# Column chunks of an alignment's accumulation skewed by one row instead of two

### What does this kernel compute?

```python
def _pairwise_euclidean(a, b):
    aa = jnp.sum(a * a, axis=-1)[:, None]
    bb = jnp.sum(b * b, axis=-1)[None, :]
    return jnp.sqrt(jnp.maximum(aa + bb - 2.0 * (a @ b.T), 0.0))

def _dtw_cost(D):
    row0 = jnp.cumsum(D[0])
    def row_step(prev_row, d_row):
        first = d_row[0] + prev_row[0]
        def col_step(left, inp):
            d_ij, up, diag = inp
            r = d_ij + jnp.minimum(jnp.minimum(up, left), diag)
            return (r, r)
        _, rest = lax.scan(col_step, first, (d_row[1:], prev_row[1:], prev_row[:-1]))
        ...
D = _pairwise_euclidean(small, large)     # 77 x 512
R = _dtw_cost(D)                          # 77 x 512, accumulated
i_idx, j_idx, valid = _backtrack(R, T_small, T_large)
expanded = jnp.zeros((T_large, d)).at[j_idx].add(small[i_idx] * valid[:, None])
```

### What does the change do?

DELAY becomes 1. Each lane then runs one row behind its left neighbour, STEPS is 84 instead of 91, the distances are placed one row further per lane, and the scan of step `at` waits for the shuffle of step `at - 1` rather than that of `at - 2`. The wait for lane c's distances stands before step c instead of step 2c. A lane's rows are finished one step after those of its left neighbour instead of two.

```diff
 NC = 8
 CW = S // NC
-DELAY = 2
+DELAY = 1
 LANES = 32
 STEPS = CTX + DELAY * (NC - 1)
```

### Where does the old version spend its time?

How to read it: one execution, slowest core, us unless ns; L and a number is a source line. 1 busy time by engine, 2 the same in 40 slices (tenths; PEclk the granted TensorE clock), 3 DMA queues, 4 the chain that set the end, 5 groups by cost and what they waited for, 6 DMA issues and landing times. The chain is left out here.

```text
span 676.5 us, 6740 instructions; the slowest of 8 cores (669.8 to 676.5 us)
## 1 busy us (share of the span) xinstructions
PE 394.8 (58%) x1485; PEld 237.0 (35%) x1486; DVE 501.4 (74%) x1326; ACT 275.3 (41%) x638; POOL 301.4 (45%) x169
## 2 busy tenths in 40 slices
PE   2289899496754158686868788685866420000322
PEld 1157678265423134352535353442532120000111
DVE  4368788378583597989798987989799369995655
ACT  1167766133223446473737555564835130000012
POOL 5302600160140088696977778786969410001000
PEclk9679899789695659697887969597888865555555
DMA  3495000000000334325070705234160000001000
GB/s 83 124 270 148 4 1 2 1 0 1 0 0 2 132 117 109 143 48 203 12 240 0 235 16 151 100 77 174 33 218 1 0 2 7 0 2 17 1 0 8
DMA packets 23898, 45.39 MB, mean 67 GB/s; under 512 B 7354, under 2 KB 13619, under 8 KB 23731
## 3 DMA queue, kind: packets, MB, share of 16 engines
q1 hardware_dynamic: 23219, 44.82, 21.9%
q10 hardware_dynamic: 640, 0.16, 0.2%
HBM read 42.49 MB, written 0.39 MB: 63 GB/s over the span
## 5 line engine op out<-in xcount | busy, mean ns | idle before, releaser
L1499 POOL TENSOR_TENSOR m_read<-m_state,m_c_rep 128x1024 f32<-128x1024 f32 x64 | 149.2, 2349 | 40.2 <-DVE m_state L1484 40.1
L1416 PE MATMUL bank<-m_read,ident 128*128 128x512 f32 x256 | 133.4, 666 | 47.4 <-POOL m_read L1499 47.4
L1464 POOL TENSOR_TENSOR m_inp<-m_u_kept,m_b_rep 128x1024 f32<-128x1024 f32 x40 | 93.3, 2349 | 44.6 <-DMA m_b_rep<-m_rows 32.1
L1445 ACT ACTIVATE bank<-bank,w_a 128x256 f32<-128x256 f32 x256 | 98.9, 449 | 11.6 <-DVE m_state L1484 11.1
L1484 DVE TENSOR_TENSOR_SCAN m_state<-bank,m_state,m_inp 128x256 f32<-128x256 f32 x128 | 85.1, 728 | 10.2 <-ACT bank L1445 9.2
L1484 DVE TENSOR_TENSOR_SCAN m_state<-bank,m_inp 128x256 f32<-128x256 f32 x128 | 77.6, 667 | 18.0 <-ACT bank L1445 17.2
L1416 PEld LDWEIGHTS bank<-m_read,ident 128*128 128x128 f32 x256 | 51.2, 208 | 111.7 <-POOL m_read L1499 62.8
L448 DVE TENSOR_REDUCE s_top<-bank 128x1 f32<-128x512 f32 x64 | 43.9, 685 | 14.5 <-PE bank L395 13.3
L529 ACT ACTIVATE s_prob<-bank,s_shift 128x512 f32<-128x512 f32 x64 | 43.9, 688 | 23.6 <-DVE s_shift L455 23.5
L1563 PE MATMUL bank<-m_h_t,w_taps 128*128 128x256 f32 x128 | 47.1, 546 | 5.2 <-ACT m_h_t L1598 5.2
L2077 PE MATMUL bank<-db_follow,db_below 77*77 77x512 f16 x2 | 1.3, 633 | 77.4 <-DVE db_follow L2020 75.4
(11 more groups left out here) (420 smaller groups left out, 746.0 us busy)
## 6 DMA issues: line engine op xcount, KB each, us to landing
m_b_rep<-m_rows SPq DMA_DIRECT2D x32, 512.0 KB, 10.4
m_c_rep<-m_rows SPq DMA_DIRECT2D x32, 512.0 KB, 10.6
w_taps<-in_mb_conv SPq DMA_DIRECT2D x1, 2048.0 KB
w_in_w<-in_mb_in SPq DMA_DIRECT2D x1, 1024.0 KB
s_k<-kparts SPq DMA_DIRECT2D x6, 128.0 KB
s_q<-qparts SPq DMA_DIRECT2D x6, 128.0 KB
w_out_w<-in_mb_out SPq DMA_DIRECT2D x1, 512.0 KB
w_xp_w<-in_mb_xp SPq DMA_DIRECT2D x1, 384.0 KB
```

What stands on the lines that cost most here:

```text
L1416: done = pe.matmul(self.chip.bank[:, SUM, :], self.chip.ident[:], m.read[:, q % READS, n].rearrange("p c t -> p (c t)"), start=(p == 0 and ...
L1445: last = a.activation(self.half(DECAY + at % DECAYS, c), m.step[:, c], ACT.Exp, scale=m.w.a[:, k // CHUNKS, c, n:n + 1])
L1464: return eng.tensor_tensor(lanes(m.inp[:, q % INPUTS]), u.unsqueeze(1).broadcast_to([P, PAIR, NCH, CH]), over_channels(m.b_rep, p), ALU.mult)
L1499: g.tensor_tensor(m.read[:, q % READS], lanes(m.state[:, p]), over_channels(m.c_rep, p), ALU.mult)\
```

### How fast was the old version?

| | before |
|---|---|
| time, median of 3 runs | 678.46 us (678.04 to 680.02) |
| the profiled execution's own time | 678.33 us |
| its span, slowest core | 676.5 us (cores: 669.8 to 676.5) |
| VectorE busy | 501.4 us (74%) |
| TensorE matmuls busy | 394.8 us (58%) |
| accumulation, first to last scan (core 6) | 558.0 to 614.5 us |
| scans: count, mean | 91, 340 ns |
| minima: count, mean | 91, 213 ns |
| shuffles: count, mean | 89, 139 ns |
| first instruction of the trace back | 622.78 us |

### What did the forecast say?

The prediction took the end to be set by when row 77 is done plus the whole hand-on DMA queue, about 16 us. Its terms, 5.3 + 0.5 - 0.3 = 5.5 us, gave 684.0 us, range 682.0 to 686.0.

### Faster or slower?

Run time went up by 1.4%.

| | before | with one row of skew |
|---|---|---|
| time, median of 4 runs each | 679.00 us (678.04 to 680.02) | 688.72 us (688.00 to 689.31) |
| ratio, with its 95% interval | | 1.0143 (1.0127 to 1.0160) |
| the profiled execution's own time | 678.33 us | 688.70 us |
| its span, slowest core | 676.5 us | 686.9 us (cores: 681.0 to 686.9) |
| steps of the accumulation | 91 | 84 |

The kernel became 9.7 us slower although it makes seven steps fewer. One step in the timeline of VectorE on the slowest core (core 0), after the change: start us, duration us, instruction.

What follows compares the result with a forecast made beforehand.

Steps and rivals of the forecast that it cites:

- What bounds the stage: Accumulation to trace back: the end is set by when row 77 is done plus the queue of 8 pairs, about 16 us.
- The removed steps bring nothing: Tail of the accumulation: the 7 removed steps, 4.4 us, hardly set the end.
- The price of the wait: Scan waiting for the shuffle just issued: about 0.07 us more per step, so row 77 comes 5.3 us later.
- The late distances: Lane 7's distances, needed near 562.9 at step 7, land by about 563.7: an estimated stall of 0.5 us.
- The gap in the queue: Hand-on DMAs after the accumulation: an issue queue filled without the first gap gives back about 0.3 us.

### Why was the prediction right in its direction and wrong in its size?

The main cause of the 9.7 us is a wait for the instruction just issued. With one row of skew every scan needs the shuffle that stands directly before it on VectorE, and the scan starts 0.24 us after that shuffle's start instead of 0.10 us. A step grows from 0.624 to 0.767 us, and the first lane's 77 rows are done 10.7 us later. This is shown by changing only that wait: with the skew left at two rows, and the scan made to wait for the shuffle just issued, the kernel took 689.07 us, ratio 1.0145 to before. With one row of skew and that dependence removed (the shuffle writes into a spare tile, and a scan waits only for the shuffle before the last) it took 679.14 us, ratio 1.0006.

- **What bounds the stage.** The prediction held that VectorE's chain sets when the first lane is done, and that from there a queue of 16 DMAs, handing rows back, sets the start of the trace back. Right: from the first of these DMAs to the trace back 16.7 us pass before, 17.2 after, 17.2 with the dependence removed and 16.9 with two rows of skew and the stricter wait (means of 8 cores), while the last scan started 8.3, 5.0, 4.0 and 10.6 us behind that DMA on the slowest cores.
- **The removed steps bring nothing.** Right. With the dependence removed, the kernel with 84 steps at the old period took as long as that with 91; the interval of the ratio is 0.9991 to 1.0021.
- **The price of the wait.** This is the step that failed: the term for the wait was about half of what it measured. The prediction took the shuffle's drawn end, added the 0.04 us seen between the minimum's end and the scan, and got 0.07 us per step, 5.3 us over 76 steps (by its own figures the scan comes at 590.98 and not 590.97, which is 0.08 us; that slip is small). The runs show the scan 0.24 us after the shuffle's start, 0.10 us behind its drawn end, so 0.143 us per step, 76 x 0.143 = 10.9 us, of which 10.7 are seen. The gap that was read at one kind of instruction was carried to another, whose release (the moment from which a waiting instruction can start) could not be read from the trace of before at all: there nobody waited for the shuffle. An honest range would have had to carry that price as its largest unknown.
- **The late distances.** The prediction added an estimated stall of 0.5 us for lane 7, though its own times, needed near 562.9 and landed by about 563.7, allow up to 0.8 us. In the changed kernel no such stall is seen: its scans 1 to 7 each come 0.80 us after the one before, each with one more wait in front of it than the later ones, which come 0.77 us apart. The one that needs lane 7 starts 5.6 us after the first and 2.8 us after that lane's DMA was issued. With the dependence removed, where that lane's turn came already after 5.3 us, its scan started 2.5 us after the DMA's issue, four steps were held up and the first hand-on DMA came 0.4 us later than before (mean of 8 cores). So the stall is real at the old period, and the slower step hid it.
- **The gap in the queue.** The prediction gave back 0.3 us because the first DMAs would follow without a gap. It had the wrong sign: the queue took 0.5 us more. This goes with the narrow skew and not with the slow step: the means were 17.2 us in all three kernels with one row of skew and 16.7 and 16.9 us in the two with two rows. It is also uneven: with the change it grew from between 16.4 and 16.6 us to between 17.5 and 17.8 us on cores 0, 2, 4 and 6, and went from between 16.7 and 17.3 us to between 16.7 and 17.0 us on the others. What in the DMAs makes it longer no run isolates.

The Trainium skill, Perfetto Trace Analysis, section Optimizing Scalar/DVE Operations, says that the write acknowledgement of a VectorE instruction overlaps with the next instruction. The trace of before agrees as far as it can show this, in neighbours that don't wait for each other: the shuffle starts 0.15 us after a minimum that is drawn with 0.21 us. The Trainium skill, VectorE: DVE Perf Modes, section The DRAIN you can't avoid, reports a measurement of eight copies that took the same time with a semaphore after each as with one at the end. This kernel shows another price for its small instructions: with a wait on the shuffle before it the scan came 0.24 us after the shuffle's start, and without one 0.10 us, and here the measurement decides.

### What carries over to other kernels?

A lag between producer and consumer on one engine can hide how late the producer's result is released, as the second row of skew did here. Shortening it must be priced by what the consumer will then wait for, and that price can't be read from a trace in which nobody waits: the drawn end of the shuffle came 0.10 us before the scan that waited for it could start. Where a consumer needs the results of two instructions that don't depend on each other, try the one with the slower release first: with the shuffle ahead of the minimum, and all else as in the changed kernel, it took 682.91 us, so the same one-row skew lost 4.4 us instead of 10. And before steps are cut from the end of a chain, look whether the work behind it starts with the last step or, as here with DMAs that queue from the first finished lane, long before it.

### What did the hardware show that was not expected?

The gap from an instruction's drawn end to the start of the one that waits for it differs by kind on VectorE: 0.04 us after the minimum (8x64), 0.03 to 0.04 us after the scan, but 0.10 us after the 32x1 shuffle. The shuffle is preceded by a mask load that is drawn with 0.00 us; whether that makes the difference was not tried.

Two stretches of the hand-on queue after the change, from the windows of core 0 (us, busy time of each engine, TensorE clock, busy share of the 16 DMA engines, GB/s):

```profile
621.00:623.00 2.00, 0.00 (x0) 0.00 (x0) 0.56 (x2) 0.00 (x0) 0.00 (x0) 0.50 0.22 19
...
625.00:627.00 2.00, 0.00 (x0) 0.00 (x0) 0.00 (x0) 0.00 (x0) 0.00 (x0) 0.50 0.22 21
```

In these stretches the hand-on DMAs move only about 20 GB/s, at a share of 0.22, which is about 3.5 of the 16 engines. The Trainium skill, DMA: Bandwidth & Descriptors, section Why a DMA increments its semaphore by 16 and not by 1, says that a DMA is spread over the largest number of engines up to 16 that divides the outer sizes of both its sides. For transfers of 77 and 76 rows an estimate by that page is 11 and 4 engines. The measured share is below both, so this count alone doesn't account for it, and no run here changed the shapes: what sets the length of the queue stays open.
